# A long convolution inside a Trainium2 kernel: two channels at once in the two partition halves, 64 rows each

## The chip, the cores and the metric

The kernel runs on one Trainium2 chip, on all 8 cores. Each core holds 16 of the 128 batch rows and runs the same program; nothing is exchanged between the cores. The metric is the device time of one execution, taken on the slowest core, in microseconds (us). The median of three runs of the kernel before is 226.17 us, the runs lie between 225.24 and 227.77 us.

## The reference, cut to what matters

The input x has 128 batch rows, 64 channels and 1024 time steps. Four layers are added onto it, one after the other.

```python
x = x + L0(x)    # K = 2 Re(sum_n Cs * exp(dtA * t)); y = causal convolution of x with K, 1024 taps
                 # plus D * x; both x and y are masked by a length per batch row
x = x + L1(x)    # (x @ B[id1].T) @ A[id1].T, rank 16, one of 8 adapters
x = x + L2(x)    # the same with one of 64 adapters
x = x + L3(x)    # einsum('bct,bcd->bdt', x, w[id3]) + bias: mixes the channels, 64 x 64
```

The change is in L0. Each of the 64 channels has its own kernel K of 1024 taps, computed on the chip, and a causal convolution with it over 1024 steps. As a matrix, the convolution of a channel is a Toeplitz matrix: its entry at (output time t, input time s) is K[t - s]. The reference uses an FFT; the kernel multiplies with this matrix.

## The kernel before, in words

**Stages.** First VectorE computes parameters. Then the taps K are made in four groups of channels (GROUPS: channels 0 to 7, 8 to 23, 24 to 43, 44 to 63): angles and decays on GpSimd, sines and exponentials on ScalarE, their products on VectorE (`tables`), small matmuls on TensorE (`kernel_products`), a split of the result into a high and a low float16 part (`high_k`, `low_k`), and a store to a tensor `k_rows` in DRAM (`store_k`). Beside this and after it runs the convolution, channel by channel. Last comes a tail over 8 pairs of batch rows that does L1 to L3 (`down`, `turn_back` and what follows).

**The convolution.** Time is cut into 8 blocks of 128 steps. For a channel the kernel needs, for each lag d of 0 to 7 blocks, a 128 x 128 piece of the Toeplitz matrix as the stationary operand; the moving operand is x, time on the partitions, 16 batch rows x (8 - d) blocks as columns. x and K are each split into a high and a low float16 part, and three of the four products are formed, so a channel takes 24 matmuls with 128, 112, ... 16 columns (`convolve`). x arrives with time reversed inside a block (`x_back`), and is split by ScalarE (`high_x`) and GpSimd (`low_x`).

**The table.** A Toeplitz piece needs no arithmetic: partition p reads K shifted by p. One DMA per channel (`load_toeplitz`, line 310, on the sync queue) reads 64 overlapping rows of 4352 bytes from `k_rows`, each one tap further, into 64 partitions. The other 64 partitions need the same rows, shifted by 64 taps. VectorE copies them there (`copy_rows`, line 687). Which half is loaded and which is copied alternates with the channel (`upper`). There are TS = 10 slots for tables; the sync queue waits on the count of convolved channels before it loads into a slot again.

**Results.** Four channels share a PSUM bank. After four channels VectorE writes the sum over the loaded x where the mask allows it (`keep`, line 707), ScalarE casts it to a high part (`high_x1`, line 480) and VectorE forms the low part (`low_x1`, line 712). Three banks serve in turn (CONV_BANKS), so TensorE waits for `keep` three chunks back.

**Order.** All order is written out by hand, one program per engine, with semaphores between. A chunk is four channels, a group of x is eight (XC). At given channels TensorE inserts other work: turning adapter tables (`turn_b`, line 852, and `turn_a`, line 860, for the tail), joining them (`join`, line 873), and the kernel products of groups 2 and 3 (K_AFTER). VectorE and ScalarE have the matching work in the same chunk. GpSimd's queue loads x and x_back and gathers the adapter rows; the sync queue carries the first loads, all table loads and, at the end, the output.

Of the kernel before, what the change touches and what calls it, by code (L numbers as in the profile page):

```python
# [13 lines left out]
P = 128  # L14
# [3 lines left out]
H = 64  # L18
# [21 lines left out]
TS = 10  # L40
HALF = P // 2
TW = L + HALF
K_AT = (None, None, 1, 3)
K_AFTER = (None, None, 5, 13)
XHS = 3
CONV_BANKS = 3
# [24 lines left out]
def upper(h):  # L71
    return h % 2
# [31 lines left out]
SPLIT_A = (3, 4, 5, 6, 9, 11, 12, 13)  # L104
GATHER_B, GATHER_A = (5, 7), (6, 8)
K_TABLES = (None, None, 0, 2)
IW_AT = 8


def beside(jobs, n):  # L110

    return [k for k, h in enumerate(jobs) if h // BANK_CH == n]
# [6 lines left out]
def storage(nc, ctx):  # L119
# [26 lines left out]
    m.x_back = sb("x_back", [P, XBS, XC, JB], F32)  # L146
    m.xt = sb("xt", [P, XS * XC // BANK_CH, JB, BANK_CH], F32)
    m.xh = sb("xh", [P, XHS, XC, JB], F16)
    m.xl = sb("xl", [P, XHS, XC, JB], F16)
# [43 lines left out]
def program(nc, x, x_back, par, d_skip, consts, ids, b_tab, a_tab, w_tab, out):  # L193
    V, S, PE, GP = nc.vector, nc.scalar, nc.tensor, nc.gpsimd
    with ExitStack() as ctx:
# [21 lines left out]
        table_copied = sem("table_copied")  # L217
# [19 lines left out]
        def conv_bank(n):  # L237
            return ps[:, n % CONV_BANKS, :]
# [43 lines left out]
        def loaded_rows(h):  # L282
            return slice(HALF, P) if upper(h) else slice(0, HALF)

        with nc.Block() as block:
            @block.sync
            def _(sp):
# [5 lines left out]
                sp.dma_start(m.x_back[:, 0, :, :], x_back[:, 0:XC, :]).then_inc(first_x_back_loaded[0], 16)  # L293
                sp.dma_start(m.const[:, NFIRST:NCONST], consts[:, NFIRST:NCONST]).then_inc(rest_loaded, 16)
                for n in range(1, XBS):
                    sp.dma_start(m.x_back[:, n, :, :], x_back[:, n * XC:(n + 1) * XC, :]).then_inc(first_x_back_loaded[n], 16)
# [19 lines left out]
                for h in range(H):  # L316
                    if h < GROUPS[1][0] and h % GROUPS[0][1] == 0:
                        sp.wait_ge(first_k_stored[h // GROUPS[0][1]], 16)
                    for g in range(1, len(GROUPS)):
                        if h == GROUPS[g][0]:  # L320
                            sp.wait_ge(k_stored, 16 * E * g)
                    load_toeplitz(h)
# [9 lines left out]
            def _(gp):  # L332
# [30 lines left out]
                def load_x_back(n):  # L363
                    gp.wait_ge(xl_ready, n - XBS + 1)
                    gp.dma_start(m.x_back[:, n % XBS, :, :], x_back[:, n * XC:(n + 1) * XC, :]).then_inc(x_back_loaded[n % XBS], 16)
# [38 lines left out]
                for n in range(CHUNKS - 1):  # L404
                    if n % 2 and n // 2 + XS < XCHUNKS:
                        load_x(n // 2 + XS)
                    if n % 2 == 0 and n and n // 2 + 2 < XCHUNKS:
                        low_x(n // 2 + 2)
                        if n // 2 + 2 + XBS < XCHUNKS:
                            load_x_back(n // 2 + 2 + XBS)  # L410
                    if n == IW_AT + 1:
                        gp.wait_ge(iw_high, 1)
                        GP.tensor_tensor(m.iwl[:], m.iw[:], m.iwh[:], ALU.subtract).then_inc(iw_ready, 1)
                    if n in GATHER_B:
                        k = 2 + GATHER_B.index(n)
                        gather_quad(b_tab, m.b_s, k, b_gathered, (bt_turned, k - 1))
                    if n in GATHER_A:

                        k = 2 + GATHER_A.index(n)
                        gp.wait_ge(at_turned, k - 1)  # L420
                        gather_quad(a_tab, m.a_s, k, a_gathered, (al_ready, 2 * k - 2))

            @block.scalar
            def _(act):
                def high_x(n):
# [4 lines left out]
                    if n >= XHS:  # L430
                        act.wait_ge(conv_done, XC * (n - XHS + 1))
# [69 lines left out]
                for n in range(CHUNKS):  # L501
                    if n % 2 == 0 and n and n // 2 + 2 < XCHUNKS:
                        high_x(n // 2 + 2)
                    for k in beside(TURN_B, n):
                        high_b(k)
                    for k in beside(TURN_A, n):
                        high_at(k)
                    high_x1(n)
                    for g in range(2, len(GROUPS)):
                        if n == K_AT[g]:  # L510
                            high_k(g)
                            store_k(act, g, range(E))
                            if g + 1 < len(GROUPS):
                                decay(g + 1)
                                trig(g + 1)
# [29 lines left out]
            def _(dve):  # L545
# [153 lines left out]
                def keep(n):  # L699

                    dve.wait_ge(conv_done, BANK_CH * (n + 1))
# [29 lines left out]
                def keep_mix(k):  # L731

                    dve.wait_ge(g_done, k + 1)
# [14 lines left out]
                for h in range(0, BANK_CH):  # L748
                    copy_rows(h)
                low_k(1)  # L750
                make_mask()
                turns(2)
                for n in range(CHUNKS):
                    following = range(BANK_CH * (n + 1), BANK_CH * (n + 2)) if n + 1 < CHUNKS else ()
                    for h in following[:1]:
                        copy_rows(h)
                    keep(n)
                    for h in following[1:]:
                        copy_rows(h)
                    if n:  # L760
                        low_x1(n - 1)
                    for k in beside(TURN_B, n):
                        low_b(k)
                    for k in beside(TURN_A, n):
                        low_at(k)
                    for k in beside(JOIN, n):
                        if k == 0:
                            dve.wait_ge(mix_loaded, 16)
                        keep_mix(k)
                    for g in range(2, len(GROUPS)):  # L770
                        if n == K_TABLES[g]:
                            tables(g)
                        if n == K_AT[g]:
                            low_k(g)
                            if g + 1 < len(GROUPS):
                                turns(g + 1)
                    for p in range(PAIRS):
                        if n == SPLIT_A[p] + 1:
                            low_a(p)
                    if n == IW_AT - 1:  # L780
                        add_identity()
                low_x1(CHUNKS - 1)
# [27 lines left out]
            def _(pe):  # L810
# [16 lines left out]
                def convolve(h):  # L827

                    if h % XC == 0:
                        pe.wait_ge(xl_ready, h // XC + 1)  # L830
                    n = h // BANK_CH
                    if h % BANK_CH == 0 and n >= CONV_BANKS:
                        pe.wait_ge(x1_ready, n - CONV_BANKS + 1)
                    pe.wait_ge(table_copied, h + 1)
                    base = HALF if upper(h) else 0
                    to = conv_bank(n)[:, (h % BANK_CH) * JB:(h % BANK_CH + 1) * JB]
                    slot = h // XC % XHS
                    for d in range(J):
                        cols = slice(base + P * d, base + P * (d + 1))
                        for part, xs in ((0, m.xh), (0, m.xl), (1, m.xh)):  # L840
                            last = PE.matmul(to[:, d * B:JB], m.toep[:, h % TS, cols, part], xs[:, slot, h % XC, 0:JB - d * B],  # L841
                                             start=(d == 0 and part == 0 and xs is m.xh), stop=(d == J - 1 and part == 1))
# [37 lines left out]
                for h in range(H):  # L880
                    convolve(h)
                    for g in range(1, len(GROUPS)):
                        if h == K_AFTER[g]:
                            kernel_products(g)
                    for jobs, do in ((TURN_B, turn_b), (TURN_A, turn_a), (JOIN, join)):
                        if h in jobs:
                            do(jobs.index(h))
# [107 lines left out]
```

## Time and profile before

| | |
|---|---|
| median of 3 runs | 226.17 us |
| the profiled execution | 225.69 us |
| its span, core 6 | 223.9 us |
| spans of all cores | 221.1 to 223.9 us |
| VectorE busy | 169.0 us, 75% |
| TensorE matmul busy | 134.8 us, 60% |
| ScalarE busy | 70.7 us, 32% |
| GpSimd busy | 72.1 us, 32% |
| DMA, mean over the span | 162 GB/s |

Busy is the time in which an engine has an instruction in flight; the span goes from the first to the last instruction. Matmuls are pipelined and their ends are modelled, so the distance between two starts says more of their pace than the duration of one. The granted clock of TensorE (PEclk) is given as a share of full speed. The DMA share is the mean busy share of the core's 16 DMA engines.

### The profile page before, as it was taken

The numbers are of one execution on the slowest core, as the hardware profiler recorded it, in microseconds if no ns is written. First come the engines' busy times: TensorE is split into PE (matmuls) and PEld (weight loads), VectorE is DVE, ScalarE is ACT, GpSimd is POOL, SyncE is SP. The second block draws the span as 40 slices with busy tenths as digits, with TensorE's granted clock in tenths as the row PEclk, the third lists the DMA queues.
The fourth block names the chain that finished last, engine by engine and source line by source line (L and its number), as shares of the span: only waits on it lengthen the run. The fifth ranks groups of instructions, "written<-read, shape, count | busy, mean of one in ns | idle before, by whom it ended". The sixth has DMA issues, their size and how long they took to land.

```text
span 223.9 us, 5425 instructions; the slowest of 8 cores (221.1 to 223.9 us)
## 1 busy us (share of the span) xinstructions
PE 134.8 (60%) x2352; PEld 117.3 (52%) x2352; DVE 169.0 (75%) x275; ACT 70.7 (32%) x106; POOL 72.1 (32%) x65
## 2 busy tenths in 40 slices
PE   0000100631486519948694996857967399999982
PEld 0000000631486519948694996747966386556640
DVE  1899796999939993999499799699899824554441
ACT  2135053006401831254322224213331134334441
POOL 1578794665681096050063053080000000000000
PEclk9999999995558555996999599997999859999998
DMA  4996149725798635999999999997530001222233
GB/s 106 247 341 154 40 163 217 179 32 149 204 259 205 161 100 121 264 236 236 227 191 273 276 188 257 228 235 177 161 95 3 0 3 74 113 97 94 98 136 145
DMA packets 14010, 36.31 MB, mean 162 GB/s; under 512 B 5346, under 2 KB 5538, under 8 KB 13986
## 3 DMA queue, kind: packets, MB, share of 16 engines
q1 hardware_dynamic: 8850, 25.49, 44.6%
q0 software_dynamic: 2992, 10.23, 16.7%
q10 hardware_dynamic: 2144, 0.25, 0.9%
q8 instruction: 18, 0.29, 0.6%
q14 instruction: 6, 0.05, 0.1%
HBM read 31.47 MB, written 4.49 MB: 161 GB/s over the span
## 4 chain that ended last, share of the span: by engine, by line
DVE 51%; PE 30%; issue 8%; ACT 4%; POOL 2%; DMA 1%; ACTq 1%; SPq 0%; DVEq 0%
DVE toep L687 16%; PE ps L841 8%; DVE a_hl L728 5%; PE ps L939 5%; DVE xt L707 4%; PE ps L897 4%; PE ps L860 3%; PE ps L909 3%; DVE x1l L712 3%; DVE k_rounded L627 3%; DVE k_cu L650 2%; PE ps L944 2%; PE ps L925 2%; PE ps L943 2%; DVE work L574 1%
## 5 line engine op out<-in xcount | busy, mean ns | idle before, releaser
L841 PE MATMUL ps<-xh,toep 128*128 128x128 f16 (+7 forms) x1024 | 72.7, 211 | 28.0 <-DVE toep L687 25.2
L841 PEld LDWEIGHTS ps<-xh,toep 128*128 128x128 f16 x1024 | 68.3, 108 | 29.9 <-issue 15.2
L841 PE MATMUL ps<-xl,toep 128*128 128x128 f16 (+7 forms) x512 | 69.5, 211 | 0.1
L687 DVE COPY toep<-toep 64x2048 f16<-64x2048 f16 x64 | 52.5, 820 | 1.9
L841 PEld LDWEIGHTS ps<-xl,toep 128*128 128x128 f16 x512 | 51.8, 108 | 0.2 <-issue 0.2
L819 PE MATMUL ps<-k_v,k_u 128*32 128x32 f32 x128 | 2.6, 243 | 49.2 <-DVE k_v L656 49.2
L819 PEld LDWEIGHTS ps<-k_v,k_u 128*32 128x32 f32 x128 | 2.1, 153 | 49.4 <-issue 26.9
L480 ACT ACTIVATE x1h<-xt 128x512 f16<-128x512 f32 x16 | 10.0, 628 | 42.3 <-DVE xt L707 42.2
L707 DVE COPY_PREDICATED xt<-mask,ps 128x512 f32<-128x512 uint8 x16 | 11.8, 738 | 14.4 <-PE ps L841 14.1
L351 POOL TENSOR_TENSOR xl<-x_back,xh 128x1024 f16<-128x1024 f32 x8 | 17.2, 2145 | 1.2 <-ACT xh L432 1.1
L370 POOL DMA_DIRECT2D xt<-in_x x5 | 3.0, 608 | 42.0 <-DVE x1l L712 42.0
L728 DVE SCALAR_TENSOR_TENSOR a_hl<-work,a_hl 64x1024 f16<-64x1024 f32 x8 | 14.5, 1818 | 0.2
L712 DVE TENSOR_TENSOR x1l<-xt,x1h 128x512 f16<-128x512 f32 x16 | 12.0, 751 | 0.6
L800 DVE TENSOR_TENSOR ql<-ps,qh 64x128 f16<-64x128 f32 x8 | 2.3, 289 | 13.4 <-ACT qh L538 13.4
L786 DVE TENSOR_TENSOR toep<-ps,toep 128x1024 f16<-128x1024 f32 x8 | 9.7, 1215 | 2.6 <-ACT toep L527 2.5
L542 ACT ACTIVATE toep<-ps,wn 128x512 f32<-128x512 f32 x8 | 5.5, 687 | 17.4 <-PE ps L944 17.4
L527 ACT ACTIVATE toep<-ps 128x1024 f16<-128x1024 f32 x8 | 8.2, 1023 | 8.4 <-PE ps L897 8.4
L860 PE MATMUL ps<-const,work 128*128 128x64 f32 x64 | 9.2, 304 | 2.4 <-DVE btl L717 2.4
L432 ACT ACTIVATE xh<-x_back 128x1024 f16<-128x1024 f32 x8 | 8.4, 1046 | 7.2 <-DMA x_back<-in_x_back 6.1
L807 DVE TENSOR_SCALAR toep<-ps,wn 128x512 f32<-128x512 f32 x8 | 6.0, 750 | 5.6 <-PE ps L944 5.6
L860 PEld LDWEIGHTS ps<-const,work 128*128 128x128 f32 x64 | 8.7, 219 | 2.6 <-issue 2.6
L346 POOL TENSOR_TENSOR k_su<-k_su,par 128x640 f32<-128x640 f32 (+1 forms) x3 | 4.3, 1438 | 17.7 <-ACT k_cu L437 17.7
(134 smaller groups left out, 313.6 us busy)
## 6 DMA issues: line engine op xcount, KB each, us to landing
toep<-k_rows SPq DMA_DIRECT2D x64, 272.0 KB, 6.9
out<-toep SPq DMA_DIRECT2D x8, 512.0 KB, 2.7
x_back<-in_x_back POOLq DMA_DIRECT2D x6, 512.0 KB, 9.5
xt<-in_x POOLq DMA_DIRECT2D x5, 512.0 KB, 8.2
xt<-in_x SPq DMA_DIRECT2D x3, 512.0 KB, 9.7
x_back<-in_x_back SPq DMA_DIRECT2D x2, 512.0 KB, 6.8
const<-in_consts SPq DMA_DIRECT2D x1, 288.0 KB
mix<-in_consts SPq DMA_DIRECT2D x1, 256.0 KB
```

The costliest lines, as they stand in the source:

```text
L351: GP.tensor_tensor(m.xl[:, n % XHS, :, :], m.x_back[:, n % XBS, :, :], m.xh[:, n % XHS, :, :], ALU.subtract).then_inc(xl_ready, 1)
L432: S.activation(m.xh[:, n % XHS, :, :], m.x_back[:, n % XBS, :, :], ACT.Copy).then_inc(xh_ready, 1)
L480: S.activation(by_time(m.x1h, n), x_chunk(n), ACT.Copy).then_inc(x1h_ready, 1)
L687: V.tensor_copy(to, of).then_inc(table_copied, 1)
L707: V.copy_predicated(x_chunk(n), m.mask[:].rearrange("p j b h -> p (j b) h"), conv_bank(n).rearrange("p (h t) -> p t h", h=BANK_CH)).then_i ...
L712: V.tensor_tensor(by_time(m.x1l, n), x_chunk(n), by_time(m.x1h, n), ALU.subtract).then_inc(x1l_ready, 1)
L728: V.scalar_tensor_tensor(m.a_hl[others, p, :], m.a_s[rows, p // 2 % 2, :], A_SCALE, m.a_hl[rows, p, :], ALU.mult, ALU.subtract).then_inc(a ...
L786: V.tensor_tensor(m.xnl[:, p % 2, :], turned(p), m.xnh[:, p % 2, :], ALU.subtract).then_inc(xnl_ready, 1)
L841: last = PE.matmul(to[:, d * B:JB], m.toep[:, h % TS, cols, part], xs[:, slot, h % XC, 0:JB - d * B], start=(d == 0 and part == 0 and xs i ...
L860: last = PE.matmul(turned_a[:, j, :, :], m.a_s[:, k % 2, j * P:(j + 1) * P], const(m, "ident_a").rearrange("p (b l r) -> p b l r", b=4, l= ...
L897: last = PE.matmul(turned(p)[:, j * P:(j + 1) * P], xs[:, j, 2 * p:2 * p + 2, :].rearrange("p b h -> p (b h)"), m.ident[:], start=start, s ...
L939: PE.matmul(ps[:, 4 + half, :], w[:, p, :], xs[:, p % 2, cut], start=(i == 0), stop=False)
```

## The change

Two channels, c and c + 4, are now convolved together. Channel c lies in partitions 0 to 63, channel c + 4 in partitions 64 to 127, for the table as well as for x. Time is cut into 16 blocks of 64 steps (LAGS), so a channel contracts over 64 rows and its Toeplitz piece is 64 x 128. For each lag and each of the three products there are two matmuls, one on the lower 64 partitions and one on the upper 64, into two PSUM banks. The number of columns is 128 for lags 0 and 1, 112 for lags 2 and 3, and so on. The table of a channel is now complete in its 64 partitions; `copy_rows` and its semaphore are gone. One DMA loads the tables of both channels. There are TS = 8 slots of a pair each. The convolution uses four PSUM banks. The host lays out `x_back` to match; its size is unchanged. The orders on VectorE, ScalarE and GpSimd are rewritten from chunks of four channels to groups of eight, and inserted work is placed anew.

```diff
-TS = 10
+TS = 8
-K_AT = (None, None, 1, 3)
-K_AFTER = (None, None, 5, 13)
+LAGS = L // HALF
-CONV_BANKS = 3
+CONV_BANKS = (0, 1, 2, 7)
+def channels(q):
+    low = q // BANK_CH * XC + q % BANK_CH
+    return low, low + BANK_CH
+K_AFTER = (None, None, 3, 7)
...
-                def load_toeplitz(h):
-                    if h >= TS:
-                        sp.wait_ge(conv_done, h - TS + 1)
-                    rows = loaded_rows(h)
-                    sp.dma_start(m.toep[rows, h % TS, :, :].rearrange("p t s -> p (t s)"),
-                                 bass.AP(m.k_rows.tensor, (h * KPAD + 1) * 2, [[2, HALF], [1, 2 * TW]])
-                                 ).then_inc(toep_loaded[h % TS], 16)
+                def load_toeplitz(q):
+                    if q >= TS:
+                        sp.wait_ge(conv_done, q - TS + 1)
+                    low, high = channels(q)
+                    sp.dma_start(m.toep[:, q % TS, :, :].rearrange("p t s -> p (t s)"),
+                                 bass.AP(m.k_rows.tensor, (low * KPAD + 1) * 2, [[(high - low) * KPAD * 2, 2], [2, HALF], [1, 2 * TW]])
+                                 ).then_inc(toep_loaded[q % TS], 16)
...
-                def copy_rows(h):
-                    dve.wait_ge(toep_loaded[h % TS], 16 * (h // TS + 1))
-                    low = m.toep[0:HALF, h % TS, HALF:TW, :].rearrange("p t s -> p (t s)")
-                    high = m.toep[HALF:P, h % TS, 0:L, :].rearrange("p t s -> p (t s)")
-                    to, of = (low, high) if upper(h) else (high, low)
-                    V.tensor_copy(to, of).then_inc(table_copied, 1)
...
+                for n in range(XCHUNKS):
+                    for h in of_group(n):
+                        for jobs, do in ((TURN_B, low_b), (TURN_A, low_at), (JOIN, keep_mix)):
+                            if h in jobs:
+                                do(jobs.index(h))
+                    keep(2 * n)
+                    keep(2 * n + 1)
+                    if n < 2:
+                        low_k(n + 2)
+                    low_x1(2 * n)
+                    low_x1(2 * n + 1)
+                    if n == 0:
+                        turns(3)
+                        tables(3)
...
+                def convolve(q):
+                    group, i = q // BANK_CH, q % BANK_CH
+                    if i == 0:
+                        pe.wait_ge(xl_ready, group + 1)
+                        if group >= 2:
+                            pe.wait_ge(x1_ready, 2 * (group - 1))
+                    pe.wait_ge(toep_loaded[q % TS], 16 * (q // TS + 1))
+                    slot = group % XHS
+                    for d in range(LAGS):
+                        first = d // 2
+                        cols = slice(HALF * d, HALF * d + P)
+                        of = slice((1 - d % 2) * JB, (2 - d % 2) * JB - first * B)
+                        for part, xs in ((0, m.xh), (0, m.xl), (1, m.xh)):
+                            for side in range(2):
+                                rows = slice(HALF * side, HALF * (side + 1))
+                                to = conv_bank(2 * group + side)[:, i * JB + first * B:(i + 1) * JB]
+                                last = PE.matmul(to, m.toep[rows, q % TS, cols, part], xs[rows, slot, i, of],
+                                                 start=(d == 0 and part == 0 and xs is m.xh), stop=(d == LAGS - 1 and part == 1))
+                    last.then_inc(conv_done, 1)
```

## Rows read from the trace of the kernel before

**Rows 1.** List of cores: span of the slowest, and its mean granted TensorE clock.

```profile
core 6: 223.9 us, clock 0.873
```

**Rows 2.** Stretches of the span: length, busy time per engine (instructions), granted clock, DMA share, GB/s.

```profile
28.00:30.00 2.00, 0.00 (x0) 0.00 (x0) 1.81 (x2) 0.80 (x2) 2.00 (x3) 1.00 0.96 334
34.00:42.00 8.00, 0.93 (x42) 0.84 (x43) 5.78 (x10) 1.96 (x3) 3.24 (x3) 1.00 1.02 227
48.00:166.00 118.00, 80.34 (x1561) 78.18 (x1562) 100.23 (x135) 38.08 (x50) 40.85 (x34) 0.80 0.84 203
90.00:154.00 64.00, 48.88 (x942) 47.57 (x940) 55.11 (x71) 20.68 (x26) 18.84 (x15) 0.92 1.00 237
160.00:162.00 2.00, 2.00 (x58) 2.00 (x55) 1.94 (x4) 1.90 (x3) 0.00 (x0) 1.00 0.42 147
178.50:223.90 45.40, 40.63 (x432) 26.04 (x432) 18.88 (x32) 16.38 (x32) 0.00 (x0) 0.91 0.23 94
```

**Rows 3.** The chain of waits that ended last, shares of the span by engine and line.

```profile
DVE 51%; PE 30%; issue 8%; ACT 4%; POOL 2%; DMA 1%; ACTq 1%; SPq 0%; DVEq 0%
DVE toep L687 16%; PE ps L841 8%; DVE a_hl L728 5%; PE ps L939 5%; DVE xt L707 4%; PE ps L897 4%; PE ps L860 3%; PE ps L909 3%; DVE x1l L712 3%; DVE k_rounded L627 3%; DVE k_cu L650 2%; PE ps L944 2%; PE ps L925 2%; PE ps L943 2%; DVE work L574 1%
```

**Rows 4.** Costliest groups: line, engine, operation, count, busy us, mean ns, idle before.

```profile
L687 DVE COPY toep<-toep 64x2048 f16<-64x2048 f16 x64 | 52.5, 820 | 1.9
```

**Rows 5.** Who waited for whom: us in total, times, longest us.

```profile
PE ps L841 <- DVE toep L687: 25.2, 16, 7.4
SPq L310 <- PE ps L841: 75.3, 48, 6.1
```

**Rows 6.** Timeline of VectorE: start us, us, engine, line, operation.

```profile
41.05 5.70 DVE L687 COPY toep<-toep 64x2048 f16<-64x2048 f16 x4
46.78 0.32 DVE L660 TENSOR_TENSOR khl<-ps,khl 128x128 f16<-128x128 f32 x1
...
83.09 0.82 DVE L656 TENSOR_TENSOR k_v<-k_tv,k_ev 128x640 f32<-128x640 f32 x1
...
176.35 0.73 DVE L707 COPY_PREDICATED xt<-mask,ps 128x512 f32<-128x512 uint8 x1
176.97 1.50 DVE L712 TENSOR_TENSOR x1l<-xt,x1h 128x512 f16<-128x512 f32 x2
```

**Rows 7.** Chain of waits in order of time: start us, us, what.

```profile
63.58 3.07 PE ps L841 x48
...
105.63 1.96 PE ps L860 x16
...
153.40 1.08 PE ps L873 x24
```

**Rows 8.** Timeline of TensorE: start us, us, line, operation.

```profile
45.14 0.23 PE L841 MATMUL ps<-xh,toep 128*128 128x128 f16 x1 [0.27 <-DVE toep L687]
...
45.96 0.17 PE L841 MATMUL ps<-xl,toep 128*128 128x16 f16 x1
45.99 0.17 PE L841 MATMUL ps<-xh,toep 128*128 128x16 f16 x1
...
62.60 0.76 PE L819 MATMUL ps<-k_v,k_u 128*32 128x32 f32 x40 [4.05 <-DVE k_v L656]
```

**Rows 9.** DMA issues: what, queue, count, KB each, median us to landing.

```profile
toep<-k_rows SPq DMA_DIRECT2D x64, 272.0 KB, 6.9
...
x_back<-in_x_back POOLq DMA_DIRECT2D x6, 512.0 KB, 9.5
xt<-in_x POOLq DMA_DIRECT2D x5, 512.0 KB, 8.2
...
work<-in_a_tab,idx POOLq DMA_INDIRECT x4, 8.5
```

**Rows 10.** DMA queues from 34 to 42 us: packets, MB, share of 16 engines.

```profile
q1 hardware_dynamic: 515, 1.82, 101.9%
```

**Rows 11.** Timeline of the sync queue from 31 to 50 us.

```profile
31.90 4.94 SPq L310 DMA_DIRECT2D toep<-k_rows  x8
```

More of the change, by code:

```diff
@@ L66, with first_pair @@
 NIDS = B + QUADS + PAIRS
-def upper(h):
-    return h % 2
+def channels(q):
+    low = q // BANK_CH * XC + q % BANK_CH
+    return low, low + BANK_CH
+def first_pair(g):
+    return min(q for q in range(H // 2) if max(channels(q)) >= GROUPS[g][0])
 def shape_constants():
@@ L102, with of_group @@
 TURN_B, TURN_A, JOIN = (19, 31, 39, 46), (26, 34, 42, 51), (32, 41, 48, 56)
[L104 to L112, printed above, removed]
+SPLIT_A = (1, 1, 2, 2, 4, 4, 5, 6)
+GATHER_B, GATHER_A = (2, 3), (3, 4)
+K_AFTER = (None, None, 3, 7)
+IW_AT = 3
+def of_group(n):
+    return range(n * XC, (n + 1) * XC)
 class Core:
@@ L403, in _ @@
                 GP.memset(m.ql[:], 0.0).then_inc(ql_cleared, 1)
[L404 to L410, printed above, removed]
+                for n in range(XCHUNKS):
+                    if n and n + 2 < XCHUNKS:
+                        low_x(n + 2)
+                        if n + 2 + XBS < XCHUNKS:
+                            load_x_back(n + 2 + XBS)
                     if n == IW_AT + 1:
@@ L500, in _ @@
                 high_x(2)
[L501 to L515, printed above, removed]
+                for n in range(XCHUNKS):
+                    if n and n + 2 < XCHUNKS:
+                        high_x(n + 2)
+                    for h in of_group(n):
+                        for jobs, do in ((TURN_B, high_b), (TURN_A, high_at)):
+                            if h in jobs:
+                                do(jobs.index(h))
+                    if n < 2:
+                        high_k(n + 2)
+                        store_k(act, n + 2, range(E))
+                    high_x1(2 * n)
+                    high_x1(2 * n + 1)
+                    if n == 0:
+                        decay(3)
+                        trig(3)
                     for p in range(PAIRS):
@@ L747, in _ @@
                 tables(1)
-                for h in range(0, BANK_CH):
-                    copy_rows(h)
                 low_k(1)
+                turns(2)
                 make_mask()
[L752 to L776, printed above, removed]
+                tables(2)
+                for n in range(XCHUNKS):
+                    for h in of_group(n):
+                        for jobs, do in ((TURN_B, low_b), (TURN_A, low_at), (JOIN, keep_mix)):
+                            if h in jobs:
+                                do(jobs.index(h))
+                    keep(2 * n)
+                    keep(2 * n + 1)
+                    if n < 2:
+                        low_k(n + 2)
+                    low_x1(2 * n)
+                    low_x1(2 * n + 1)
+                    if n == 0:
+                        turns(3)
+                        tables(3)
                     for p in range(PAIRS):
-                        if n == SPLIT_A[p] + 1:
+                        if n == SPLIT_A[p]:
                             low_a(p)
-                    if n == IW_AT - 1:
+                    if n == IW_AT:
                         add_identity()
-                low_x1(CHUNKS - 1)
                 def low_turned(p):
@@ L985 @@
         rows = np.concatenate([np.broadcast_to(lens[own], (P, B)), id_t, id_w], axis=1)
[L986 removed]
+        x_back = x[own].reshape(B, XCHUNKS, 2, BANK_CH, J, 2, HALF)[..., ::-1].transpose(2, 6, 1, 3, 5, 4, 0).reshape(P, H // 2, 2 * JB)
+        in_maps.append({"in_x": x_mixed, "in_x_back": arr(x_back), "in_par": par, "in_d": d_skip, "in_consts": consts, "in_ids": arr(rows), "in_b_tab": b_tab,
                         "in_a_tab": a_tab, "in_w_tab": w_tab})
```

64 lines of the change are left out of this document (26 added, 38 removed).

## The prediction

> **What bounds the kernel now.** I read the list of cores first: the slowest, core 6, spans 223.9 us and the others lie within 3 us of it, so one core stands for all [rows 1]. Its profiled execution took 225.69 us, so 1.8 us lie outside the span, and it is 0.5 us under the median of 226.17 us. Then the chain of waits: 51% of the span is VectorE, and its largest line is the copy of half tables, L687, with 16% [rows 3]. The costliest groups put that line at 64 copies of 820 ns, 52.5 us [rows 4]. In the list of waits TensorE's convolution waits for the same copy for 25.2 us, and the sync queue waits 75.3 us for TensorE, that is, for a free slot, before it may load the next table [rows 5]. Last the table by stretches: from 90 to 154 us VectorE is 86% busy (55.1 of 64), TensorE 76%, and the share of the 16 DMA engines stands at 1.00 with 237 GB/s [rows 2]. So the middle has two bounds of nearly one height. The copy is the one on the chain; the transfers are right behind it. The convolution ends with the last subtraction at 178.5 us, and what follows takes 45.4 us [rows 2, 6].
>
> **What goes.** 64 copies, 52.5 us of VectorE, and the waits behind them. Between 41 and 47 us VectorE copies four tables and only then finishes the taps of group 1 [rows 6]; these taps are stored some 4 us earlier without it.
>
> **What is as it was.** The casts and subtractions on x_back, the selects and the subtractions by chunk keep count and shape. Their order moves by one chunk: the last two selects now come together, which puts a select of 0.73 us more behind the last matmul [rows 6]. Front (to 31.9 us) and tail (45.4 us) keep their code. The issues that move on GpSimd's queue (x three groups ahead) wait for subtractions that come no later, relative to TensorE, than now: nothing.
>
> **TensorE.** Before, a channel is 8 lags x 3 products = 24 matmuls with 128 to 16 columns. Now a pair of channels has 16 lags x 3 x 2 = 96 with 64 rows each, against 48, and twice the columns. At full clock a channel takes 0.87 us from its first matmul at 45.14 to its last at 45.99 [rows 8], at half clock two take 3.07 us [rows 7]. If the two partition halves run side by side, a pair costs what two channels cost, 1.7 us at full clock; if they don't, 4 x 0.87 = 3.5 us, and at half clock 6.1 us. That small matmuls can overlap is seen once: 40 products into four column strips take 0.76 us, 19 ns each [rows 8], while the narrowest of a full-height channel come every 25 to 30 ns. I take 96 x 25 ns = 2.4 us. The Trainium skill ("TensorE: Matmul & The Clock Gate", Measured speedup vs the span model) gives 3.07 for four row tiles of the array; half of that, 1.54, is an estimate of 2.3 us for a pair, and the forecast would not move by it, since TensorE is not what ends it.
>
> **The loads of the tables.** This decides. Now a load fills 64 partitions from a source whose outermost count is 64; it is 272 KB [rows 9], and all 16 engines share such loads: alone in flight they keep the 16 at 101.9% [rows 10]. The new one fills 128 partitions, but its source pattern has three levels: 2 channels, then 64 rows, then 4352 bytes. The bytes in all are the same (32 x 544 KB). But a transfer has to be cut among 16 engines somewhere. Every large transfer in rows 9 has 64 or 128 outermost on both sides, which 16 divides. Cut along its outermost level, the new source gives 2 parts, and two engines do the work of sixteen. No row shows such a pattern, so the bounds are: all 16 engines (the first rival) and 2. I take 2: cutting the outermost loop needs no rewriting of the pattern, and a cut at the second level would have to cross a step that is not uniform (from row 63 of one channel to row 0 of another). The Trainium skill ("DMA: Bandwidth & Descriptors", Why a DMA increments its semaphore by 16 and not by 1) states just this rule: the number of engines is the largest up to 16 that divides the slowest dimension of both patterns, and from the sync queue they are the lowest-numbered ones. By that it would be 2, the same two for every load.
>
> The price of one engine comes from three rows. From 34 to 42 us tables are alone in flight: 227 GB/s at share 1.02 is 13.9 GB/s per engine, 313 ns for a row of 4352 bytes [rows 2, 10]. At 28 to 30 us, into 128 partitions, it is 334 at 0.96, 21.7 GB/s or 200 ns; at 160 to 162 us, tables with little else, 147 at 0.42, 21.9 GB/s or 199 ns [rows 2]. With 14 engines silent each of the two has less to contend with than in any row, so I take somewhat less than the lightest, 180 ns (160 ns as lower end, 300 ns as upper).
>
> The sum, in us from the span's start:
> - first table load issued: 31.9 [rows 11], about 1 to the first byte;
> - 32 pairs x 64 rows per engine x 0.18 = 369;
> - the rest on the same two engines: 6 x_back, 5 x and 4 gathered tables of 512 KB [rows 9] are 7.9 MB, a sixteenth each is 0.49 MB, 21 at 23 GB/s;
> - loads done at 423; last pair at half clock 3.1, since TensorE mostly waits; then selects, cast and subtractions 3: 429;
> - tail 45.4, to 474; 1.8 outside the span: 476, and half a microsecond for the median: **477 us**.
>
> Nothing hides this. The queue can run 8 pairs ahead, but TensorE needs 3 us where a load takes 11.5. The copies saved are free time on VectorE, and what is late everywhere is the table: TensorE waits for the transfer 28 times or so, the selects for TensorE, the casts for the selects. The taps of groups 2 and 3 are ready long before their loads come up.
>
> **Rival 1, the other sign: all 16 engines share a pair's load.** For it: that is how every load of the trace runs, and a pattern may be recast before it is issued. Then the transfers left at 48 us, 0.84 x 118 = 99 us of engine time [rows 2], start at some 47.5, as the taps of group 1 come earlier, and end at 147. Tables of group 3 are ready near 74 instead of 84 [rows 6]: of the 16 copies ahead of them, 13 us at 820 ns, I count 10 on the path. From there 24 pairs x 2.4 + eight turnings of 1.96 and four joins of 0.9 to 1.08 [rows 7], 20 us, reach 152; with 3 for the selects 155. Time 155 + 47.2 = 202 to 203 us; with perfect overlap the transfers set the end and it is 198, at half clock throughout 212. It decides if a pair's load lands within some 5 us; above 5 us a pair (28 x 5 = 140 from 47.5, which is past today's 178.5) it turns slower.
>
> **Rival 2: 16 engines, but the halves don't overlap.** Then the change only doubles TensorE's work. Group 1 ends at 76, 24 x 3.5 + 20 = 104, 180, with 3 more 183: 183 + 47.2 = 230 us. Against it speaks the overlap of strips in rows 8. The Trainium skill (Trainium Kernel Development and Optimization, Best Practices) says to tile always to 128 partitions; by that this would be the outcome, 230 us. No row here has 64-row matmuls side by side.
>
> **Rival 3: 2 engines at the contended price.** With 300 ns a row, 614 instead of 369: 722 us. Into 64 partitions that is what was paid; for it speaks that the overlapping source rows are the same.
>
> **How the numbers follow.** Two engines: 0.83, of which a tenth beyond 300 ns or below 160 ns. Rival 1: 0.11. Rival 2: 0.04. Something between that measures as no change: 0.02. The forecast is that of the likeliest case, 477 us. Its own range is 32 x 64 x 0.16 = 328 at the bottom, 436 us, and toward rival 3 at the top, 700 us; it leaves out the 17% of the others and a little of its own, so I start it at 430. Rival 1 has its own range of 197 to 212. Chances, where 1% is about what a measurement of this kernel can tell from no change: faster 0.11, the same 0.02, slower 0.87.
>
> **What would show it.** In the profile after: 32 issues of 544 KB with a median landing near 90 us (eight in flight at 11.5 each) instead of 6.9; the share of the DMA engines at 0.13 to 0.2 and some 45 to 55 GB/s from 32 to 420 us; TensorE waiting for the transfer of the table, in gaps of some 9 us a pair, and its granted clock at the lower level between; VectorE under 30% busy. The overlap of halves shows by itself in a pair of 96 matmuls: 1.7 to 2.5 us at full clock and 3.1 at half, or 3.5 and 6.1. I am wrong if landings stay under 10 us: then the share is at 1.00 with 230 GB/s or more, and rival 1 or 2 holds, told apart by the length of a pair. If the share is right and the time is not, the price of a row is what I missed.

## The result, and the profile after

The changed kernel takes 458.78 us (458.0 to 459.51), the kernel before, on the same chip, 226.97 (225.24 to 228.31): ratio 2.03, interval 2.02 to 2.04. The profiled execution took 459.51 us, 2.2 outside its span of 457.3. Some executions show the cores of a die at a lower granted clock and take a few per cent longer; ratios leave these out, and of that kind are both executions of eighth_bytes and the 277.52 us of halves_in_turn below. The page of the changed kernel (L312 loads a pair's table, L829 is the convolution): span, busy time, transfers by slice and by queue, and the shares of the chain.

```profile
span 457.3 us, 8395 instructions; the slowest of 8 cores (454.3 to 457.3 us)
PE 174.0 (38%) x3888; PEld 155.1 (34%) x3888; DVE 112.6 (25%) x211; ACT 71.7 (16%) x106; POOL 68.9 (15%) x65
...
PEclk9999756555565565655575566655666665557999
DMA  7831421113114121411151211211111111100323
GB/s 174 243 95 55 127 92 53 58 53 131 54 57 131 53 91 54 131 51 54 53 168 51 83 61 54 91 53 53 53 53 53 54 54 53 54 20 6 135 93 138
...
q1 hardware_dynamic: 7890, 25.48, 15.0%
...
DMA 70%; SPq 13%; PE 10%; DVE 5%; issue 1%; ACT 0%; DVEq 0%
```

From the fourth slice to the 35th the rate returns to 51 to 55 GB/s again and again: that is the table loads alone. The pieces at 131 and 168 are x and the gathered tables coming on top. The chain was VectorE's for 51% [rows 3]; now 70% of it is one transfer after another and 13% the sync queue that issues them. The list of waits of the changed kernel (total us, times, longest), against 25.2 us on the copy before [rows 5], and the one line of the loads (shortest, median, longest ns that the queue was held by an issue; first and last start):

```profile
PE ps L829 <- DMA toep<-k_rows: 235.2, 32, 11.6
...
L312 SPq DMA_DIRECT2D toep<-k_rows x32: 560/10502/15845, 32.2 to 370.1; - x32
```

Each of the 32 pairs waits for its table, 7.3 us in the mean. Then stretches of the changed kernel (columns as in [rows 2]): a steady piece in which nothing but tables is moved, and the tail.

```profile
300.00:350.00 50.00, 25.05 (x542) 24.23 (x536) 7.12 (x12) 4.42 (x6) 0.00 (x0) 0.60 0.13 54
412.00:457.30 45.30, 40.54 (x432) 25.95 (x432) 19.06 (x33) 16.41 (x32) 0.00 (x0) 0.94 0.23 94
```

A share of 0.13 of sixteen engines is two engines. TensorE's timeline in that piece: the first matmuls of four pairs.

```profile
309.89 0.29 PE L829 MATMUL ps<-xh,toep 64*128 64x128 f16 x2 [3.98 <-DMA toep<-k_rows]
...
320.61 0.29 PE L829 MATMUL ps<-xh,toep 64*128 64x128 f16 x2 [7.58 <-DMA toep<-k_rows]
...
331.41 0.29 PE L829 MATMUL ps<-xh,toep 64*128 64x128 f16 x2 [4.81 <-DMA toep<-k_rows]
...
342.03 0.29 PE L829 MATMUL ps<-xh,toep 64*128 64x128 f16 x2 [6.10 <-DMA toep<-k_rows]
```

Three steps in 32.14 us are 10.71 us a pair; over 64 rows on each of two engines that is 167 ns a row of 4352 bytes, 26 GB/s per engine. And the end of it, from the chain in order of time of the changed kernel:

```profile
370.06 36.18 DMA toep<-k_rows
...
406.29 3.14 PE ps L829 x96
...
410.88 1.31 DVE x1l L706 x2
...
412.24 1.46 PE ps L898 x24
```

The last load is issued at 370.1 and lands 36 us later: 3.4 loads of 10.7 us are in flight, not eight. The last pair takes 3.14 us at the lower clock, and the last subtraction ends at 412.2.

### The profile page after: what moved, and what is told of

It reads as the page before. It is cut to its first block, busy times and chain, and to the rows that moved or that the text cites. A ratio compares the mean times of both kernels' runs of the same rounds, so it can differ in the third digit from the quotient of the medians.

```text
span 457.3 us, 8395 instructions; the slowest of 8 cores (454.3 to 457.3 us)
## 1 busy us (share of the span) xinstructions
PE 174.0 (38%) x3888; PEld 155.1 (34%) x3888; DVE 112.6 (25%) x211; ACT 71.7 (16%) x106; POOL 68.9 (15%) x65
## 4 chain that ended last, share of the span: by engine, by line
DMA 70%; SPq 13%; PE 10%; DVE 5%; issue 1%; ACT 0%; DVEq 0%
DMA toep<-k_rows 69%; SPq L312 13%; PE ps L928 2%; PE ps L886 2%; PE ps L898 2%; DMA k_rows<-khl 1%; PE ps L933 1%; PE ps L932 1%; PE ps L914 1%; DMA const<-in_consts 1%; DVE work L576 1%; PE ps L829 1%; PE ps L910 1%; DVE work L612 1%; DVE x1l L706 0%
## 5 line engine op out<-in xcount | busy, mean ns | idle before, releaser
L829 PE MATMUL ps<-xh,toep 64*128 64x32 f16 (+7 forms) x2048 | 100.1, 245 | 235.2 <-DMA toep<-k_rows 235.2
L829 PEld LDWEIGHTS ps<-xh,toep 64*128 64x128 f16 x2048 | 92.0, 127 | 238.8 <-DMA toep<-k_rows 187.3
L829 PE MATMUL ps<-xl,toep 64*128 64x128 f16 (+7 forms) x1024 | 96.7, 244 | 0.0
L829 PEld LDWEIGHTS ps<-xl,toep 64*128 64x128 f16 x1024 | 67.1, 128 | 0.0
L701 DVE COPY_PREDICATED xt<-mask,ps 128x512 f32<-128x512 uint8 x16 | 10.7, 719 | 128.7 <-PE ps L829 128.7
L711 DVE TENSOR_TENSOR btl<-ps,bth 128x1024 f16<-128x1024 f32 x4 | 4.9, 1224 | 84.4 <-ACT bth L465 84.4
L465 ACT ACTIVATE bth<-ps 128x1024 f16<-128x1024 f32 x4 | 4.1, 1025 | 82.7 <-PE ps L840 82.7
L848 PE MATMUL ps<-const,work 128*128 128x64 f32 x64 | 13.5, 397 | 0.0
L848 PEld LDWEIGHTS ps<-const,work 128*128 128x128 f32 x64 | 12.8, 305 | 0.1
L840 PE MATMUL ps<-const,b_s 128*128 128x128 f32 x64 | 11.7, 355 | 0.0
L840 PEld LDWEIGHTS ps<-const,b_s 128*128 128x128 f32 x64 | 10.9, 266 | 0.1
```

What stands on the lines that cost most here:

```text
L701: V.copy_predicated(x_chunk(n), m.mask[:].rearrange("p j b h -> p (j b) h"), conv_bank(n).rearrange("p (h t) -> p t h", h=BANK_CH)).then_i ...
L829: last = PE.matmul(to, m.toep[rows, q % TS, cols, part], xs[rows, slot, i, of], start=(d == 0 and part == 0 and xs is m.xh), stop=(d == LA ...
L840: last = PE.matmul(turned_table[:, j, :], m.b_s[:, k % 2, j * P:(j + 1) * P], const(m, "ident_b"), start=True, stop=True)
L848: last = PE.matmul(turned_a[:, j, :, :], m.a_s[:, k % 2, j * P:(j + 1) * P], const(m, "ident_a").rearrange("p (b l r) -> p b l r", b=4, l= ...
```

## The experiments

Differences are against the changed kernel unless said otherwise. Where a kernel was run once, its time is that run's.

**Two loads instead of one: is it the outermost count?** (two_loads)

```diff
-                    sp.dma_start(m.toep[:, q % TS, :, :]...,
-                                 bass.AP(..., [[(high - low) * KPAD * 2, 2], [2, HALF], [1, 2 * TW]])
+                    for side, h in enumerate(channels(q)):
+                        sp.dma_start(m.toep[HALF * side:HALF * (side + 1), q % TS, :, :]...,
+                                     bass.AP(..., (h * KPAD + 1) * 2, [[2, HALF], [1, 2 * TW]])
...
```

> The changed kernel with one edit: a pair's table comes in two loads of 64 rows, one for each half, with 64 as the outermost count, instead of one load with 2 outermost. Theory E (the load is cut among engines at its outermost count, so 2 of 16 work): both halves now run on all 16, landings of about 7 us, DMA share near 1.00 in the middle, and the time of rival 1 on record, 202 us, between 198 and 212. Rival P (something else in the change is slow, such as rows read for two channels at once or writes to 128 partitions): stays above 400 us. If the halves of the matmuls don't overlap at full clock (rival 2 on record) it is 230 us.

236.91 us (236.45 to 240.16), ratio to before 1.046 (1.038 to 1.054). The same bytes by 64 loads of 272 KB, and 222 us of the loss are gone; the DMA share from 90 to 154 us is .81 to .87, by core, instead of .13 in the steady piece. But it is not the 202 of rival 1: it is slower than the kernel before. TensorE's waits of this kind here and in the kernel before, and two of them in the timeline of two_loads:

```profile
PE ps L829 <- issue: 39.5, 18, 6.1
...
PE ps L841 <- issue: 2.7, 3, 1.3
...
91.87 0.23 PE L829 MATMUL ps<-xl,toep 64*128 64x64 f16 x1 [6.11 <-issue]
...
99.16 0.22 PE L829 MATMUL ps<-xh,toep 64*128 64x16 f16 x3 [3.87 <-issue]
```

"issue" is a wait for nothing that the profile shows, and the gaps lie in the middle of a pair, where the code has no wait at all. That is a second question, taken up below.

**Plain patterns, but 62 rows and 2: is it the count or the three levels?** (rows_62_2)

```diff
+                    for side, h in enumerate(channels(q)):
+                        for r0, r1 in ((0, 62), (62, 64)):
+                            sp.dma_start(m.toep[HALF * side + r0:HALF * side + r1, q % TS, :, :]...,
+                                         bass.AP(..., (h * KPAD + 1 + r0) * 2, [[2, r1 - r0], [1, 2 * TW]])
...
```

> As two_loads, but each half's load is cut into a load of 62 rows and one of 2 rows, all of them plain two-level patterns. Theory E: the largest number up to 16 that divides 62 is 2, so the two engines carry 31 + 1 rows of each half, 64 for a pair, as in the changed kernel: 455 us within 3 percent, and issues that hold the sync queue for about 10 us a pair. Rival Q (a three-level source pattern is what is slow, in the queue that generates it): as fast as two_loads, about 202 us.

458.1 us, 53 GB/s again, `q1` at 14.9% of sixteen engines. No pattern here has three levels, and the largest divisor of 62 up to 16 is 2.

**61 rows and 3** (rows_61_3; the same diff with 61 for 62)

> The changed kernel with each half of the pair's table loaded as 61 rows and 3 rows. Theory E (the outermost count alone sets over how many DMA engines a load is cut: 61 has no divisor up to 16 but 1, 3 has 3): 61 rows go through one engine each, 32 pairs x 2 halves x 61 rows x 0.167 us = 652 us if every load starts on the same engine, with the rest of the traffic and the work ahead and behind 740 to 780 us, at 26 to 30 GB/s in the middle. If successive loads start on different engines, up to half of that, 420 to 460 us. Rival (anything but a count of 2 is spread over many engines): as the kernel with two 64-row loads, 235 to 250 us.

777.4 us. The slices of its page, and two pieces of its chain, each the sync queue held by one load of 61 rows:

```profile
GB/s 229 80 79 52 28 28 31 77 27 28 28 81 28 52 27 56 49 28 28 27 102 27 53 28 28 53 27 28 27 28 28 27 28 27 28 27 28 10 99 119
...
78.05 9.95 SPq L313
88.43 9.95 SPq L313
```

Half the rate of the changed kernel, 27 or 28 GB/s, and 163 ns for each of 61 rows: one engine, the same one for every load. Only the count changed. With 2, 1 and 16 parts measured, the cut along the outermost level is shown. The largest divisor up to 16 and the greatest common divisor with 16 are the same for 64, 62, 61 and 2, so these runs don't tell the two rules apart.

**Another queue** (two_queues: from the ninth pair on, every second load is issued by ScalarE)

```diff
+                    for q in (4 * n + 5, 4 * n + 7):
+                        if n and q < H // 2:
+                            load_pair(act, q)
...
```

> The changed kernel, but from the ninth pair on every second load is issued by ScalarE's queue instead of the sync queue, with the same three-level pattern. Theory E with the same two engines for every such load, whichever queue issues it: no change, 455 us within 3 percent. Rival Q (each queue works through such a load by itself, 11.4 us each): two loads run side by side, 24 pairs x 5.7 us saved, about 320 us.

462.35 us. 20 loads went by SyncE's queue, 12 by ScalarE's, and the slices return to 52 to 55 GB/s, where two queues on different engines would bring twice that: both use the same two engines.

**The loads on GpSimd's queue** (gpsimd_queue: the same pattern, all loads from the ninth pair on)

```diff
+                    for q in range(4 * n + 8, min(4 * n + 12, H // 2)):
+                        load_pair(gp, q)
...
```

> The changed kernel, but from the ninth pair on the loads are issued by GpSimd's queue with the same three-level pattern. The first eight pairs, on the two engines, end near 125 us. The Trainium skill (DMA: Bandwidth & Descriptors, Why a DMA increments its semaphore by 16 and not by 1) states that this queue takes consecutive engines from a moving position: four loads in flight then use 8 engines, 24 pairs take 24 x 11.4 / 4 = 68 us plus waits of a group, and the kernel ends between 240 and 300 us. If GpSimd's loads go to the same two engines it stays at 455 us.

329.74 us, above the 240 to 300 expected. Its queues (packets, MB, share), its packets by size beside those of the changed kernel, its landings and the stretch from 200 to 260 us; then the queues from 150 to 154, from 190 to 192 and from 222 to 226 us:

```profile
q0 software_dynamic: 27952, 23.69, 34.8%
q1 hardware_dynamic: 4770, 12.11, 10.9%
...
DMA packets 34900, 36.57 MB, mean 112 GB/s; under 512 B 26226, under 2 KB 26418, under 8 KB 34866
DMA packets 13060, 36.48 MB, mean 80 GB/s; under 512 B 4386, under 2 KB 4578, under 8 KB 13026
...
toep<-k_rows POOLq DMA_DIRECT2D x24, 544.0 KB, 29.2
...
200.00:260.00 60.00, 35.41 (x1047) 33.81 (x1046) 18.26 (x33) 12.99 (x16) 18.11 (x18) 0.75 0.86 150
...
q0 software_dynamic: 84, 0.17, 12.7%
q1 hardware_dynamic: 44, 0.19, 12.4%
...
q0 software_dynamic: 73, 0.32, 51.0%
...
q0 software_dynamic: 144, 0.63, 103.4%
```

The share of .86 looks as if this queue spread each load over most engines, but it doesn't. From 150 to 154 us it has one load in flight, issued at 147.5, and takes 12.7% of sixteen engines: two. From 190 to 192 us there are four, issued together at 172.2, and they take 51.0%, eight engines; from 222 to 226 us eight loads fill all sixteen. So the count of 2 binds each load here too, and what differs is that successive loads go to different engines, as was expected of this queue. The rows stay whole: both kernels have 8,482 packets of 2 KB or more, and what the queue adds is 21,840 packets under 512 B. The miss has two measured parts. A row costs more when many engines work, some 460 ns in the last of these pieces (103.4% of sixteen engines for 4 us, 144 packets) against 167 with two, so a load takes 29.2 us in the median and not 11.4; why it costs more was not tried. And TensorE waits for the last of the sync queue's eight loads until 156.6 us, not 125. The loads were also issued a group at a time behind TensorE (GpSimd waits 64.1 us for it), so how much of the miss is the row and how much is my placement stays open.

**The halves one after the other: do they overlap when taken in turn?** (halves_in_turn; two_loads with the lower half's 48 matmuls first)

```diff
-                    for d in range(LAGS):
+                    for sd, d in ((sd, d) for sd in range(2) for d in range(LAGS)):
...
-                            for side in range(2):
+                            for side in (sd,):
...
```

> two_loads with the same 96 matmuls of a pair in another order: the 48 of the lower half first, then the 48 of the upper half, so that neighbours share their 64 partitions. If the halves ran side by side before (1.7 us a pair at full clock, 3.1 at half), a pair now takes 3.5 us at full and 6.1 us at half clock, and the kernel takes 250 to 275 us, as some of the gaps are absorbed. If order makes no difference to the overlap: 237 us.

276.28 us (275.04 to 277.52), just above the 250 to 275 expected. Two pieces of its chain, a pair at the higher clock and one at the lower:

```profile
154.39 3.46 PE ps L829 x95
...
172.92 5.94 PE ps L829 x95
```

And one of the chain of two_loads, at the higher clock:

```profile
155.33 1.94 PE ps L829 x99
```

Ninety-nine matmuls in 1.94 us are 1.9 for a pair of 96, against 3.46. So 64-row matmuls on the two partition halves run side by side when neighbours in the order are of different halves, and not when 48 of one half come first. The order also decides whether neighbours write the same PSUM bank, as each half has its own; no run keeps the one and changes the other, so which of the two it is stays open. This is rival 2's price, 3.5 and 6.1, made real by an order alone; the changed kernel has the good order.

**What are the gaps without a releaser?** Three kernels on two_loads. Theory F: TensorE's own instructions come late, as they too are fetched by DMA. Theory G: the gaps belong to many small matmuls, whatever the transfers. half_bytes loads half of each row from the ninth pair on, eighth_bytes an eighth, two_products leaves out the product with xl (64 matmuls a pair).

```diff
+                        cut = TW if q >= TS else 2 * TW          # half_bytes; TW // 4 in eighth_bytes
+                        sp.dma_start(m.toep[...][:, 0:cut], bass.AP(..., [[2, HALF], [1, cut]])
...
-                        for part, xs in ((0, m.xh), (0, m.xl), (1, m.xh)):
+                        for part, xs in ((0, m.xh), (1, m.xh)):  # two_products
...
```

> two_loads, but from the ninth pair on a load brings only the first half of each row of the table (2176 of 4352 bytes); the rest of the table stays from the pair before, so the results are those of other taps. TensorE has the same instructions. In two_loads TensorE stands idle 39.5 us in 18 gaps in the middle of pairs, where nothing is waited for. Theory F (its instructions arrive late, as their 16 KB packets pass through the same DMA engines as the tables, and those are full): the DMA share falls below 0.7 after the ninth pair, the gaps fall below 15 us in all, and the time is 205 to 218 us. Rival G (the gaps belong to the 64-row matmuls or to their number alone): gaps of 35 to 45 us stay and the time is 230 us or more.

> two_loads without the product of the high part of the table with the low part of x: 64 instead of 96 matmuls a pair, the transfers unchanged. Theory F: the gaps shrink with the number of instructions needed per microsecond, below 20 us, though the transfers are as dense, and with a third of the work gone the time is 200 to 212 us. Rival G': gaps set by the density of the transfers alone: 35 us or more stay and the time is 220 us or more.

> The kernel with the pair's table in two 64-row loads, from the ninth pair on only an eighth of each row is loaded (the rest of the table is stale), so its convolution is not the reference's from there; every matmul and wait stays. Theory F (the gaps of TensorE without a releaser are its instructions coming late behind the transfers): with an eighth of the bytes the DMA share of 90 to 154 us falls from .51 (half the bytes) to under .25, and TensorE's gaps without a releaser after 90 us fall from 16.3 us to under 4; those before 90 us, where the first eight whole tables are still on their way, stay near 12; 205 to 213 us. Theory G (the gaps belong to the many small matmuls themselves, whatever the transfers): after 90 us at least 12 us of gaps stay, and the time stays at 216 to 220 us.

Gaps of L829 (L830) without a releaser between 90 and 154 us, over the eight cores:

```
                DMA share    gaps, us: median (lowest to highest)   median number   time, us
two_loads       .81 to .87   17.0 (12.7 to 21.7)                    11              236.91
half_bytes      .46 to .53   10.8 (9.2 to 13.2)                     10              218.96
eighth_bytes    .29 to .35    7.9 (6.8 to 11.2)                     9               212.37
two_products    .85 to .91   16.1 (13.8 to 16.7)                    6               215.76
```

Neither theory's bounds held in any of the three. With an eighth, F wanted under 4 us at a share under .25, and G at least 12 us; it is 7.9 us at .29 to .35. Over the whole kernel half_bytes has 21.6 to 29.1 us of gaps by core (F under 15, G 35 to 45) and two_products 25.9 to 30.8 (F under 20, its rival 35 or more). The size of the gaps follows the transfers, a part stays. Three things narrow it. The queue called instruction has 18 packets before, 30 in two_loads, 22 in two_products:

```profile
q8 instruction: 30, 0.49, 1.0%
```

TensorE executes 2 x 2352, 2 x 3888 and 2 x 2864 loads and matmuls in these three. Divided by 18, 30 and 22 that is 261, 259 and 260: this queue carries TensorE's instructions, 16 KB for some 260. And its packets stand at a nearly fixed distance from the gaps. In the trace of two_loads they start at 66.39, 74.67, 79.32, 89.24, 96.38, 107.07 and 112.69 us (one at 100.88 has no gap behind it); the gaps end at 69.25, 77.37, 82.74, 91.87, 99.16, 109.75 and 115.40, each 2.6 to 2.9 us later, once 3.4, where the packet itself took 2.1 us instead of some 1.2. Before, the packets at 68.19, 94.26 and 106.64 precede the ends of its only gaps in that time, 70.87, 97.13 and 109.20, by 2.6 to 2.9 us. The third is the number of matmuls between the ends of these gaps in two_loads, four of the six stretches (the first count in brackets; the other two have 127 and 128):

```profile
69.20:77.30 8.10, 4.49 (x128) 4.30 (x128) 3.20 (x4) 2.00 (x3) 7.78 (x8) 0.69 0.84 187
77.30:82.70 5.40, 3.77 (x128) 3.67 (x128) 0.00 (x0) 0.00 (x0) 1.25 (x2) 0.68 0.66 167
...
99.10:109.70 10.60, 9.33 (x255) 8.95 (x255) 3.28 (x5) 2.39 (x4) 1.02 (x1) 0.73 0.74 189
109.70:115.30 5.60, 2.37 (x128) 2.26 (x128) 3.04 (x3) 2.93 (x3) 2.78 (x2) 0.98 0.97 236
```

It is 128, give or take one, the matmuls of one packet with their loads, and twice that where the packet at 100.88 was in time. Some gaps of up to 0.7 us lie off this grid (on core 1 of two_loads three of some 0.5 us near 120 us); their cause stays open. A gap on the grid is TensorE out of instructions until a packet has come, and it goes on some 3 us after the packet starts. With 96 small matmuls in 1.9 us a packet of some 130 matmuls with their loads lasts 2.6 us of convolution; with 48 large ones in 1.7 us, 4.6. Where TensorE is slow (halves_in_turn, 3.46 us a pair, 4.7 a packet), the gaps are 0.3 to 1.4 us on seven cores, and none on the eighth, at a DMA share of .51 to .79. The position of the gaps is measured, and that they are a matter of instructions is shown by the counts; that the packet waits its turn among the loads' packets is argued from their size falling with the share, and the part that an eighth of the bytes leaves is argued from the 3 us and may in part be the gaps off the grid.

**What the transfers hold in the kernel before** (act_copies_two, act_copies_one: the kernel before, with ScalarE doing two or one of every four half-table copies)

```diff
+                def copy_rows_act(h):
+                    act.wait_ge(toep_loaded[h % TS], 16 * (h // TS + 1))
...
+                    S.activation(to, of, ACT.Copy).then_inc(act_copied, 1)
```

> The kernel before (128-row matmuls, copies of half tables), with ScalarE doing two of every four copies, at some 1.8 us each, on an engine that was 32 percent busy. If VectorE's copies were the bound of all stages: 32 x 0.8 = 26 us less, 201 us. If the transfers (share 1.00 from 90 to 154 us) hold the middle and only the stages before and after it gain: 214 to 222 us. If ScalarE's queue now delays the casts that others wait for: 225 us or more.

> The kernel before, with one of every four half-table copies on ScalarE instead of VectorE (the kernel with two of four gave 216.6 us). If the transfers alone hold the middle, as the run with two of four has it with a DMA share of 1.00, one of four already frees VectorE of 13 us and gives nearly the same: 216 to 220 us. If VectorE's copies still hold TensorE up (25.2 us of waits on them before), 220 to 224 us, half of the gain. If ScalarE's slower copies are what is paid for in the run with two, one of four is faster than that: 212 to 216 us.

Two of four: 216.6 us (214.06 to 216.86), ratio .956 (.948 to .964). One of four: 219.41 us (218.19 to 220.82), ratio .967 (.957 to .978). The stretch of act_copies_two, and its copies and waits:

```profile
90.00:154.00 64.00, 49.14 (x975) 47.75 (x973) 41.23 (x54) 52.48 (x42) 18.53 (x15) 0.92 1.00 233
...
L441 ACT ACTIVATE toep<-toep 64x2048 f16<-64x2048 f16 x32 | 61.1, 1909 | 8.1 <-DMA toep<-k_rows 7.3
L711 DVE COPY toep<-toep 64x2048 f16<-64x2048 f16 x32 | 26.3, 822 | 0.9
...
PE ps L870 <- DVE toep L711: 18.9, 11, 6.7
```

A copy costs ScalarE 1909 ns instead of 822 and is still better placed there. VectorE falls from 86% busy to 64% in this stretch, yet TensorE does 49.1 us of work in it as before (48.9), and the share is 1.00 as before: the middle is held by the transfers, as the two bounds of nearly one height suggested and as the second of the three cases expected (214 to 222 us). What is gained lies outside it: the last matmul of the convolution starts at 169.9 instead of 174.8 us, and 4 us more come behind it. One of four was expected at 216 to 220 us if the transfers alone hold the middle. The second copy in four adds some 3 us, within intervals that overlap. Both versions take less time than both kernels of this case; the interval of one of four lies below 1 as well, but too near it for a firm verdict.

## Why the prediction was right, and where it was not

**Two engines, not sixteen.** Held. After the fact it rests on more than the share: 2 parts give some 53 GB/s with three levels (after) and with plain patterns of 62 rows, 61 rows give 27 or 28, and 64 bring 199 to 210 from 90 to 154 us. The Trainium skill's rule ("DMA: Bandwidth & Descriptors", Why a DMA increments its semaphore by 16 and not by 1: the largest number up to 16 that divides the slowest dimension) agrees with all four runs, and its lowest-numbered engines on the hardware queues with the two queues that gain nothing from each other.

**The price of a row.** Taken 180 ns, measured 167: 32 x 64 x 0.167 = 343 instead of 369 us. The direction (less than the lightest row seen, as 14 engines are silent) was right, its size too small by 26 us.

**The other traffic on these engines.** Taken 21 us. Loads were done at 406.3; from 33 on that is 373, less 343 leaves 30. This term was 9 us too small, and covered a third of the row's error. The GpSimd queue's 7.87 MB took 7.4% of sixteen engines between 33 and 406 us, 28 us each.

**Last pair, selects, tail.** 3.1 + 3 us and 45.4 forecast; 3.14, 2.8 and 45.1 measured. Sum 406.3 + 5.9 + 45.1 + 2.2 outside = 459.5. The 477 is high by 18 us, and 17 of it are the two terms on the loads.

**TensorE's pair.** I took 2.4 us. It was 1.9 at the higher clock in two_loads and 3.14 at the lower after, where two channels took 1.7 and 3.07 before [rows 7, 8]: the overlap is nearly whole. My estimate of 2.3 from the speedup of 3.07 that the Trainium skill gives ("TensorE: Matmul & The Clock Gate", Measured speedup vs the span model) was too high as well.

**Taps of group 1.** They are finished at 42.70 us instead of 46.78 [rows 6], 4.1 us earlier, as said; it buys nothing.

**Eight loads in flight, landing near 90 us.** Wrong. An issue, 444 ns before, now holds the sync queue for 10.5 us in the median, so only 3.4 are in flight and the last landed after 36 us. It cost nothing here, since the two engines never ran dry, but the step had a free queue in it and there was none.

**Rival 1, sixteen engines, 202 us.** The mechanism that it names (fewer copies, earlier taps, a short pair) is there, the time is not: two_loads takes 236.9. The step that failed is "24 pairs x 2.4 + 20": the pairs are shorter than that, but 39.5 us of gaps lie within them, where the list of waits of the kernel before has 2.7 us in three. I counted matmuls and copies and not instructions; doubling their number at half their size is what makes the gaps, and with the transfers at .85 makes them long. So had the load been cut sixteenfold, my verdict "faster" would have been wrong too. The bound that I gave it, slower above 5 us a pair, was meant for late tables and no run tried it.

**Rival 2, no overlap, 230 us.** It is what halves_in_turn measured as 3.46 us a pair; the time is 276, as all 32 pairs are then on the path with TensorE 82% busy, where I had laid group 1 aside and taken the turnings and the pairs at full clock. From 60 to 230 us the granted clock is 0.81 in the mean, and at the lower level a pair takes 5.94 us.

## What to carry to other kernels

Before two transfers are merged into one, look at the outermost count of both patterns: it decides how many engines one load gets, and a load that looks tidier at 2 x 64 x n took 10.7 us here, where two at 64 x n take 2.5 by an estimate from the 227 GB/s of [rows 2]. When a change doubles the number of TensorE's instructions, count them against the instruction queue's packets (260 a packet, 128 matmuls with their loads) as well as their columns, above all where the transfers are already full. And where two engines bound a stretch nearly equally, move work from the one to an idle third before removing it by a new layout: two copies of four on ScalarE brought more than the whole new contraction with a well-cut load.

## What the runs showed of the hardware that I had not expected

- An issue of a load that goes to two engines held SyncE's queue for 10.5 us (median of 32), where one cut sixteenfold takes 444 ns in the trace of before; with 61 rows to one engine 9.95 us. What the queue waits for was not tried.
- One or two engines at work move 26 to 27 GB/s each in rows of 4352 bytes; sixteen together move 13.9 each [rows 2, 10].
- A load of 2 x 64 rows goes to two engines from each queue. From SyncE's and ScalarE's they are the same two for every load; from GpSimd's, four loads in flight use eight (share .51).
- TensorE's instructions come in packets of 16 KB for some 260 instructions; the long gaps of TensorE lie 128 matmuls apart, or a multiple of it, and it goes on 2.6 to 3.4 us after a late packet starts. That the packets share the engines of the data is argued from the size of the gaps.
- 64-row matmuls overlapped when neighbours were of different halves and banks, and not otherwise: 1.9 us a pair against 3.46, by order alone.
